# Expert tiles looked up by index, and the first items of two attentions moved into the stages before them

## The diff under test

- Tiles are ordered by layer instead of by expert: tile 0 of every expert, then tile 1 of every expert that has one, and so on. A used tile's number is a running count over 14 x 8 comparisons. Its expert and row are found by comparing that count with the 40 tile numbers on 40 partitions, and TensorE turns the two columns into a row.
- Products are stored in `slots_y` at the same row as their inputs in `slots_x`, so the list that mapped one to the other is gone. `slots_y` grows from 4480 to 16256 rows, and 16 transfers of 1016 rows fill it with zeros during a0, so that rows in front of and between the products hold numbers.
- An item's rows lie in the first layers, so its gather waits for the tiles up to that layer alone. The combination and the two normalisations of items 0 to 2 stand beside the last seven expert tiles, with the transpose of item 0 and its query projections among the last tiles.
- Item 0 of second cross attention has its context transpose, row transpose and first keys and values between the last down steps of f1. One bank of f1's sums changes from 5 to 7.
- TensorE does eight products of the identity before its first stage.

The diff, cut to its core:

```diff
+        tile_row=np.tile(LAYERS[:, None] * P + ROOM * np.arange(E), (P, 1, 1)).reshape(P, -1) * 1.0,
+        tile_far=(LAYERS[:, None] * P + ROOM * np.arange(E)).reshape(1, -1) - idle,
+        tile_expert=np.tile(np.arange(E), (P, len(LAYERS))) * 1.0,
+        tile_next=p[:, None] + 1.0, tile_idle=idle)
...
+        def keep_awake(n, bank):
+            for _ in range(n):
+                te.matmul(psum[:, bank, 0:P], ident, ident, start=True, stop=True)
...
+                if is_first(it):
+                    se.wait_ge(c_zero.sem, 1)
+                n = SLOTS // B
+                se.dma_start(slots_y[bass.ds(it * n, n), :].rearrange("r c -> (r c)").rearrange("(p f) -> p f", p=P),
+                             zeros.rearrange("p r c -> p (r c)")[:, 0:n * C // P]).then_inc(c_blank.sem, 16)
...
-            step(ve.tensor_tensor(cnt, next_slot, k["region"][0:S, :], ALU.subtract))
-            n = B * S // P
-            step(ve.tensor_tensor(over, cnt.unsqueeze(2).broadcast_to([S, E, n]),
-                                  k["steps"][0:S, :].unsqueeze(1).broadcast_to([S, E, n]), ALU.is_gt))
-            step(ve.tensor_reduce(nt, over, AX.X, ALU.add))
-            step(ve.tensor_tensor_scan(ntc, k["ones"][0:S, 0:E], nt, 0.0, ALU.mult, ALU.add))
-            step(ve.tensor_tensor(past, k["iota"][0:1, :].unsqueeze(2).broadcast_to([1, 40, E]),
-                                  ntc[0:1, :].unsqueeze(1).broadcast_to([1, 40, E]), ALU.is_ge))
-            step(ve.tensor_reduce(eidf, past, AX.X, ALU.add))
-            step(ve.tensor_tensor(past_nt, past, nt[0:1, :].unsqueeze(1).broadcast_to([1, 40, E]), ALU.mult))
-            step(ve.tensor_reduce(done_, past_nt, AX.X, ALU.add))
-            step(ve.tensor_tensor(row, k["iota"][0:1, :], done_, ALU.subtract))
-            step(ve.tensor_scalar(row, row, float(P), None, ALU.mult))
-            step(ve.scalar_tensor_tensor(row, eidf, float(ROOM), row, ALU.mult, ALU.add))
-            step(ve.tensor_copy(rowid[:, :], row))
-            step(ve.tensor_scalar(eidf, eidf, float(E - 1), None, ALU.min))
-            step(ve.tensor_copy(eid[:, :], eidf))
-            ve.tensor_copy(junk[:, word("vector")], eidf[:, 0:1]).then_inc(c_idx.sem, 1)
+            one = k["tile_next"][0:40, :]
+            step(ve.tensor_tensor(over.rearrange("s (i e) -> s i e", e=E),
+                                  next_slot.unsqueeze(1).broadcast_to([S, len(LAYERS), E]),
+                                  k["tile_row"][0:S, :].rearrange("s (i e) -> s i e", e=E), ALU.is_gt))
+            step(ve.tensor_tensor_scan(count, k["ones"][0:S, 0:n_], over, 0.0, ALU.mult, ALU.add))
+            step(ve.tensor_tensor(order, count, over, ALU.mult))
+            chain(ve.scalar_tensor_tensor(match[:, 0, :], order[0:40, :], one, k["tile_expert"][0:40, :],
+                                          ALU.is_equal, ALU.mult))
+            step(ve.scalar_tensor_tensor(match[:, 1, :], order[0:40, :], one, k["tile_far"][0:40, :],
+                                         ALU.is_equal, ALU.mult))
+            step(ve.tensor_reduce(found, match, AX.X, ALU.add))
+            ve.tensor_tensor(found[:, 1:2], found[:, 1:2], k["tile_idle"][0:40, :], ALU.add).then_inc(c_found.sem, 1)
+            ve.wait_ge(*c_turned(0))
+            ve.tensor_copy(eid_row[:, :], psum[0:1, 0, 0:80]).then_inc(c_idx.sem, 1)
+            ve.wait_ge(*c_idx(0))
+        def route_tensor():
+            te.wait_ge(*c_found(0))
+            for n in range(2):
+                ins = te.transpose(psum[0:1, 0, 40 * n:40 * n + 40], found[:, n:n + 1], ident[0:40, 0:40])
+            ins.then_inc(c_turned.sem, 1)
...
+            at = tile_row(j)
+            if is_item(j, 0):
+                se.wait_ge(*c_blank(0))
             se.wait_ge(*m_yg(j))
-            se.dma_start(slots_y[bass.ds(j * P, P), :], yg[:, r, :]).then_inc(m_st[r].sem, 16)
+            se.dma_start(slots_y[bass.ds(at, P), :], yg[:, r, :]).then_inc(m_st[r].sem, 16)
...
+                if is_item(it, TILES // R) and u < 2:
+                    if u == 0:
+                        te.wait_ge(*s_wa1(0))
+                    te.wait_ge(*m_gl(TILES - 2 + u))
+                    u_qproj(0, u, ring1.place("q%d" % u, 0))
                 j, r, turn_ = tile_of(it, u, 2)
                 if has(turn_, TILES // R):
                     m_down(j, r, turn_)
+                if is_item(it, TILES // R - 1) and u == R - 2:
+                    te.wait_ge(*m_gtv(TILES - 1))
+                    u_xtr(0, ring1.place("x", 0))
...
+            last = TILES // R - 1
             for u in range(R):
                 j, r, turn_ = tile_of(it, u, -1)
-                if has(turn_, TILES // R):
+                if is_item(it, last) or is_item(it, last - 1) and u >= R - 2:
+                    for j in {(0, R - 2): (-6, -5), (0, R - 1): (-4, -3), (1, 0): (-2, -1)}.get((it - last + 1, u), ()):
+                        m_weights(TILES + j, j % R, last)
+                elif has(turn_, TILES // R):
                     m_weights(j, r, turn_)
+                a1_front_vector(it - last, u)
...
+        def stored(b):
+            n = min(E * (((b + 1) * S - 1) // P + 1), TILES)
+            for r in range(R):
+                ge.wait_ge(*m_st[r]((n - 1 - r) // R))
 
         def gather(b):
 
-            if is_first(b):
-                for r in range(R):
-                    if m_st[r].due(TILES // R - 1):
-                        ge.wait_ge(*m_st[r](TILES // R - 1))
+            if isinstance(b, int) and b <= FRONT + 1:
+                stored(b if b <= FRONT else B - 1)
+                if b >= FRONT:
+                    ge.wait_ge(*c_cmb(b - 1))
...
-        def a1_front_vector():
-            combine(0)
-            rows1_statistics(0)
-            rows1_apply(0)
-            r1.scale(ve, 0)
-            combine(1)
-            rows1_again(0)
-            rows1_statistics(1)
-            rows1_apply_again(0)
-            rows1_apply(1)
-            r1.scale(ve, 1)
+        def a1_front_vector(it, u):
+            if is_item(it, -1) and u == R - 2:
+                combine(0)
+                rows1_statistics(0)
+            if is_item(it, -1) and u == R - 1:
+                rows1_apply(0)
+            if is_item(it, 0) and u == 0:
+                r1.scale(ve, 0)
+                combine(1)
+                rows1_statistics(1)
+            if is_item(it, 0) and u == 1:
+                rows1_again(0)
+                rows1_apply(1)
+            if is_item(it, 0) and u == 2:
+                rows1_apply_again(0)
+                r1.scale(ve, 1)
+            if is_item(it, 0) and u == 3:
+                rows1_again(1)
+                combine(2)
+                rows1_statistics(2)
+            if is_item(it, 0) and u == 4:
+                rows1_apply_again(1)
+            if is_item(it, 1) and u == 0:
+                rows1_apply(2)
 
         def a1_front_gpsimd():
-            gather(0)
-            gather(1)
+            for b in range(FRONT):
+                gather(b)
             nB.power(0)
+            nB.power(1)
             nC.power(0)
-            nB.power(1)
-            ge.wait_ge(*c_cmb(1))
-            gather(2)
             r1.bias(0)
+            nC.power(1)
+            nB.power(2)
             r1.bias(1)
...
+        def a2_front_tensor(q):
+            if q == 0:
+                te.wait_ge(*s_wa2(0))
+                transpose_ctx(0, ring2.place("ctx", 0))
+            if q == 1:
+                transpose_rows2(0, ring2.place("x", 0))
+            if q == 2:
+                x2.keys(0, 0, ring2.place("k0", 0))
+                x2.values(0, 0, ring2.place("v0", 0))
...
             f_1.scalar_ahead(g)
+            if last_group(g):
+                copy_ctx(0, ring2.bank("ctx"))
+                copy_rows2(0, ring2.bank("x"))
+                x2.copy_keys(0, 0, ring2.bank("k0"))
...
-                pipelined(eng, moe_vector, TILES // R, ahead=1, behind=1)
-                a1_front_vector()
-                pipelined(eng, a1_vector, B, ahead=2, behind=1, peel=3)
+                pipelined(eng, moe_vector, TILES // R, ahead=1, behind=1, peel=2)
+                pipelined(eng, a1_vector, B, ahead=1, behind=1, peel=3)
```

More of the change, by code:

```diff
@@ L100, in constants @@
     p = np.arange(P)
+    idle = E * ROOM + P * (p[:, None] - (TILES - IDLE)) * 1.0
     parts = dict(
@@ L124 @@
 SLOTS = E * ROOM + IDLE * P
+LAYERS = np.arange(B * S // P)
 UNROLL = 5
@@ L193, in program @@
         rows = dict(zip(ROWS, carve(first, *[(S, C)] * len(ROWS))))
-        w1e, w2e, b1e, b2e, zeros, w1r = carve(arena, (P, E, CB, F0), (P, E, F0 // P, C), (P, E, F0 // P), (P, E, C), (P, IDLE, C),
+        w1e, w2e, b1e, b2e, zeros, w1r = carve(arena, (P, E, CB, F0), (P, E, F0 // P, C), (P, E, F0 // P), (P, E, C), (P, 8, C),
                                              (P, UNROLL, CB, F0))
@@ L800, in program @@
         (eq, cand, oh1, oh2, lg2, prod, cm, m1, m2) = carve(work, *[(S, B, E)] * 6, *[(S, B)] * 3)
[L801 to L805, removed]
```

(92 more changed lines are left out.)

22 lines of the change are left out of this document (8 added, 14 removed).

## The computation

```python
# layer 0
x = x + cross_attention_16_heads_of_16(layernorm(x), ctx) @ Wo.T
logits = layernorm(x) @ router_w.T            # 8 experts, the two largest logits count
y_e = gelu(xn @ w1[e].T + b1[e]) @ w2[e].T + b2[e]
x = x + p1 * y_first + p2 * y_second
# layer 1, after a layernorm with affine weights
a = mha_self(x, x)                            # 16 heads of 32, causal mask after the softmax
x = x + a; x = x + gelu(ln(x) @ li2) @ li3    # feed-forward f1, hidden width 1024
a = mha_cross(x, ctx)                         # 16 heads of 32
x = x + a; x = x + gelu(ln(x) @ li2) @ li3    # feed-forward f2
x = x + gate * (relu(ln(x) @ w1) @ w2)        # dense feed-forward f3 with a gate from 8 logits
```

## Baseline

| what | value |
|---|---|
| median of 3 runs | 1424.54 us (1424.43 to 1429.02) |
| profiled execution | 1427.42 us, span 1425.6 us |
| PE busy | 1338.6 us, 94% |
| DVE busy | 871.6 us, 61% |
| ACT busy | 728.6 us, 51% |
| POOL busy | 386.2 us, 27% |
| DMA | 52.45 MB, HBM written 13.89 MB |
| chain that ended last | PE 60%, issue 18%, DVE 9%, POOL 8% |

### Its profile

One profiled execution on the slowest core, in us unless ns is written; L12 is line 12 of the kernel. 1 busy time (PEld: TensorE's weight loads), 2 busy tenths in 40 slices (PEclk: granted clock), 3 DMA queues, 4 the chain that ended last, 5 costly groups with the idle time before them and its releaser, 6 DMA issues.

```text
span 1425.6 us, 37956 instructions
## 1 busy us (share of the span) xinstructions
PE 1338.6 (94%) x11646; PEld 1015.3 (71%) x11647; DVE 871.6 (61%) x2370; ACT 728.6 (51%) x2349; POOL 386.2 (27%) x907
## 2 busy tenths in 40 slices
PE   6999999995999759999999989999999999999998
PEld 4777667674899747777766667777777776676666
DVE  6899999986323257777620158888888884223200
ACT  4666666662443337767741246666666665112211
POOL 0112221222000067777410114334343332001000
PEclk9999999996999969999999999999999999999999
DMA  4111111133622100000400000000000000000000
GB/s 109 48 48 53 33 53 47 53 104 102 188 94 70 56 30 21 19 13 19 163 6 1 6 6 13 7 11 8 8 11 5 11 1 1 0 1 1 13 13 26
DMA packets 42428, 52.45 MB, mean 37 GB/s; under 512 B 4681, under 2 KB 35129, under 8 KB 42233
## 3 DMA queue, kind: packets, MB, share of 16 engines
q1 hardware_dynamic: 39288, 44.25, 10.1%
q0 software_dynamic: 3072, 7.34, 1.7%
HBM read 37.69 MB, written 13.89 MB: 36 GB/s over the span
## 4 chain that ended last, share of the span: by engine, by line
PE 60%; issue 18%; DVE 9%; POOL 8%; ACT 2%; DMA 1%; DVEq 1%; POOLq 0%; SPq 0%; ACTq 0%
PE psum L389 9%; PE psum L1526 8%; PE psum L1505 7%; PE psum L358 6%; PE psum L436 5%; PE psum L948 4%; PE psum L970 4%; PE psum L417 4%; PE psum L448 4%; PE psum L430 3%; DVE nmax L365 2%; DVE work L404 2%; PE psum L1284 2%; PE psum L301 2%; POOL work L1066 2%
## 5 line engine op out<-in xcount | busy, mean ns | idle before, releaser
L374 ACT ACTIVATE wa<-psum,nmax 112x375 f32<-112x375 f32 x512 | 286.5, 574 | 124.2 <-DVE nmax L365 122.6
L365 DVE TENSOR_REDUCE nmax<-psum 112x2 f32<-112x750 f32 x256 | 229.7, 934 | 42.9 <-PE psum L358 40.2
L389 PE MATMUL psum<-const,wa 112*125 112x112 f32 x1536 | 239.2, 283 | 3.9 <-DVE work L404 2.4
L389 PEld LDWEIGHTS psum<-const,wa 112*125 112x125 f32 x1536 | 203.8, 190 | 40.2 <-issue 17.8
L404 DVE COPY work<-psum 125x448 f32<-125x448 f32 x256 | 156.7, 613 | 9.9 <-PE psum L389 9.9
L358 PE MATMUL psum<-work 32*112 32x375 f32 x1024 | 119.3, 519 | 5.4 <-issue 3.5
L417 PEld LDWEIGHTS psum<-work 125*32 125x32 f32 x3072 | 71.5, 110 | 69.9 <-issue 43.0
L1526 PE MATMUL psum<-arena 128*112 128x256 f32 x512 | 115.2, 384 | 0.8 <-ACT arena L1515 0.6
L1526 PEld LDWEIGHTS psum<-arena 128*112 128x112 f32 x512 | 91.0, 179 | 23.4 <-issue 2.3
L1517 ACT ACTIVATE arena<-psum,cols 128x448 f32<-128x448 f32 x64 | 39.9, 634 | 130.8 <-PE psum L1526 86.6
L374 ACT ACTIVATION_READ_ACCUMULATOR wa<-psum,nmax (+1 forms) x512 | 105.0, 205 | 0.0
(11 more groups left out here) (230 smaller groups left out, 2427.3 us busy)
## 6 DMA issues: line engine op xcount, KB each, us to landing
work<-slots_x SPq DMA_DIRECT2D x35, 128.0 KB, 2.0
slots_y<-work SPq DMA_DIRECT2D x35, 128.0 KB, 1.7
arena<-in_w1e SPq DMA_DIRECT2D x16, 256.0 KB, 2.7
arena<-in_w2e SPq DMA_DIRECT2D x16, 256.0 KB, 3.2
work<-in_ctxT SPq DMA_DIRECT2D x16, 187.5 KB, 2.4
work<-in_ctx SPq DMA_DIRECT2D x16, 187.5 KB
slots_x<-arena SPq DMA_DIRECT2D x8, 352.0 KB
wa<-in_a_li SPq DMA_DIRECT2D x2, 1024.0 KB, 5.7
```

The lines of the kernel that those rows point to most:

```text
L365: ve.tensor_reduce(nmax[:, 2 * p:2 * p + 2], psS[0:S, r:r + 2, 0:L], AX.X, ALU.max, negate=True).then_inc(self.mx.sem, 1)
L374: ae.activation(self.Pr[:, 2 * (p % 4) + i, :], psS[0:S, r, 0:L], ACT.Exp, bias=nmax[:, 2 * p + i:2 * p + i + 1], accum_out=sums[:, bass.d ...
L389: ins = te.transpose(bank[0:LK, i * S:(i + 1) * S], self.Pr[:, 4 * (g % 2) + r, kb * LK:(kb + 1) * LK], ident[0:S, 0:S])
```

## Measured

Run time went down by 1.7%.

The changed kernel took 1401.3 us (1400.45 to 1403.97, 4 runs) against 1424.49 us before (1424.28 to 1429.02, 4 runs). The ratio is 0.9829, with a 95% interval of 0.9813 to 0.9845: 23.2 us faster by the medians. The profiled execution took 1400.68 us, with a span of 1398.8 us.

The account below looks back on a forecast made before the run. The prediction took TensorE, 94% busy, to bound the kernel, with gains only at stage borders. Its terms, 21 + 4 + 2 + 2.5 + 0.5 - 2 = 28 us, gave 1397 us, with a range of 1389 to 1407 us.

Parts of the forecast that it names:

- The gap: Between experts' last down step and self attention's first scores: about 3.5 us of projections left, first scores 21 us sooner.
- The front's work: Beside the last expert tiles: its place in VectorE's order can delay a tile's sum or weight copy, about 1 us.
- The clock behind the gap: Start of self attention, clock 0.71 at 520 to 525 us: a TensorE that never stops gives back about 4 us.
- The routing chain: Routing before the experts: seven operations on wider tiles, a transpose and one copy, 4.5 to about 2.7 us, 2 us less.
- The second attention's front: Border of f1 and second cross attention: moving the front among the down steps gives about 2.5 us.
- The products at the start: Before TensorE's first stage: the eight products may give 0.5 us.
- The zero fill: First stage: 16.6 MB of zeros nearly double its traffic, at an expected cost of 1 us or less.
- its worst case: First stage: zeros delay each item's context load and scatter by 2.5 us, 40 us in all, 1437 us; slower 0.04.

## Looking back

### Why the prediction was right in its size, and which steps were not

The kernel became 23.2 us faster (1424.5 to 1401.3 us, ratio 0.9829, interval 0.9813 to 0.9845), where 1397 us and a gain of 28 us were forecast. The main cause is the border between experts and self attention. Between the last down step and the first scores lay 24.6 us, in which TensorE mostly waited for a chain of store, gather, combination and two normalisations; now it is 3.6 us, 21.0 us less. With the front of self attention and its gathers put back behind the last tile, and all the rest of the change kept, the gap was 25.2 us and the kernel took 1425.81 us, level with the kernel before, which took 1426.68 us when measured beside it. With only the gathers left early the gap was 18.4 us and the time 1420.6 us: about a third of the gap is store and gather, two thirds the arithmetic behind them.

- **The gap.** With the front beside the last tiles, 3.5 us of projections were to stay between last down step and first scores, 21 us less than before; 3.6 us stayed and 21.0 us came. In its content the 3.5 us was not right: it counted item 0's queries with keys and values, but what stayed is keys (1.77 us) and values (1.72 us) alone, and the two query projections, 1.04 us each, run ahead of the last two down steps. The front's work was to delay the expert stage by 1 us, and the stage grew by 1.0 us. From its first down step to the end of its last it takes 126.8 us in the kernel before, 126.9 us with the front put back behind the tiles and 127.7 us in the changed kernel.
- **The clock behind the gap.** The prediction gave 4 us to a TensorE that no longer cools down. This step failed, though the self attention stage did become 3.2 us shorter. The clock does fall in the changed kernel too, to 0.66 at 505 to 510 us. And holding the clock gained nothing: in the kernel with front and gathers put back, 68 unread products kept TensorE busy through the gap. Its granted clock stayed at 1.00 (2.4 GHz) until 525 us, and the first scores came 2.4 us closer to the last down step. Item 1's transpose then waited 4.18 us for its rows, and the total stayed at 1426.68 us beside 1427.03 us for the kernel before. The slow clock (0.50, which is 1.2 GHz) lay beside a wait. What the change removed is item 1's wait, since its rows too are normalised beside the tiles now. From item 0's scores to the first transpose of its probabilities the kernel before takes 7.0 us, with 2.14 us of waiting for item 1's rows and 1.64 us for the copy of their transpose; the changed kernel takes 3.9 us. From there to item 1's scores the two take 10.1 and 9.9 us. This cause is read from the traces and confirmed in part alone: with front and gathers put back 1.6 of the 3.2 us came back, with a wait of 1.62 us. The Trainium skill, "TensorE: Matmul & The Clock Gate", Part 1, says that the throttled state is the default and activity releases it; the trace agrees (1.00 while the products ran, 0.61 at 525 to 530 us, where TensorE had stood still for 4.18 us), but here releasing it bought nothing.
- **The routing chain.** It was to save 2 us by being shorter. It did shorten, from 4.5 us (350.16 to 354.66 us) to 2.9 us (353.83 to 356.70 us), but only 0.4 us reached TensorE. The missed step is the assumption that the first tile load waits for the indices alone. It also waits for the last scatters of rows, which in the changed kernel are under way until 358.0 us, 1.3 us after the indices are done.
- **The second attention's front.** Its transposes and first keys and values among f1's down steps were to save 2.5 us. 2.6 us came, and with this front put back behind the down steps that stretch was 2.5 us longer again. This step was right.
- **The products at the start.** The eight products of the identity were to give 0.5 us, and nothing came: the first attention scores start at 14.3 us in both kernels. Nor do these products make sure of the clock: in two traces of kernels that had them it was 0.94 and 0.89, and 0.95 and 0.88, in the first two stretches of 20 us.
- **The zero fill.** This is the term that was mis-sized: 1 us or less was forecast, and it cost 3.7 us. The prediction spread it evenly over 16 items, and its worst case was that every item is held up by 2.5 us. In the middle of the stage the fill is free: in every 20 us stretch from 100 to 280 us TensorE is as busy as before within 0.1 us, at 96 to 99 GB/s instead of 45 to 47. What costs is the end. The last two fills, issued at 301.7 and 303.2 us, meet a burst of expert weights, a bias load of 1 MB and the zeros for `slots_x`, and DMA stays busy until 316 instead of 312 us. GpSimd waits until 317.7 instead of 313.5 us for a scatter, TensorE behind it stops, and its clock falls to 0.50. With the last of the fills moved to the first item the kernel took 1397.94 us, 3.4 us less: GpSimd's wait ended only 1.0 us sooner, but the clock stayed at 1.00. The Trainium skill, "DMA: Bandwidth & Descriptors", section "Issuing engines are not separate DMA queues", says that transfers started by sync and by gpsimd end up on the same 16 engines and interleave. The trace agrees: with one fill less on SyncE's side a scatter issued by GpSimd landed 1.0 us sooner (316.7 instead of 317.7 us).

The account closes but for 0.7 us: 21.0 + 3.2 + 0.4 + 2.6 - 1.0 - 3.7 = 22.5 us, of 23.2 measured. The 5.5 us by which this sum falls short of the forecast 28 are the fill (2.7 us more than forecast), the routing (1.6 us less), the clock term (0.8 us less) and the start (0.5 us less), with 0.1 us back from the second front. That the forecast came out near the time is partly luck: the clock term was nearly the right number for another cause, and the 3.5 us of projections the right number for other work. What was not tried is the routing and the eight first products alone; for those two the verdict rests on the traces.

### What to carry to other kernels

Where a stage ends with a store that the next one gathers, order the work so that the next stage's first items are complete early, and put the whole front beside the last tiles: moving the gather alone gave 6.8 us of the gap, the arithmetic behind it 14.8 us. Before a shortened chain is counted as a gain, look for the second thing that its consumer waits for, here the last scatter. Bulk transfers with time to spare cost nothing here in steady state (96 to 99 GB/s) and 3.7 us where they met another burst (a DMA share of 0.90 to 1.02): look at the DMA share stretch by stretch, and keep them away from the stage's end.

### What the runs showed of the hardware that was not expected

A GpSimd wait that was 1.0 us shorter (316.7 instead of 317.7 us) made the kernel 3.4 us faster, because the granted clock stayed at 1.00 instead of falling to 0.70 and 0.50 in the stretches of 4 us at 316 and 320 us. The same matmuls came 1.0 us later behind the longer wait and 2.9 us later 9 us further on: a small wait more can cost several times its length. And behind the gap, a clock held at 1.00 by 68 unread products shortened 32 projections from 5.96 us (with 50 such products, after which the clock fell to 0.50) to 3.83 us without any gain in the total. What a low clock costs depends on what else is being waited for.

The clock at the start scatters too. With the same eight products ahead of it, GpSimd's row normalisation of the last items started at 307.9 us where the granted clock was 1.00 in the first 40 us, and at 310.6 us where it was 0.94 and 0.89: 2.7 us that belong to no edit. The granted clock in f2 and f3 does as well: 210.5 us from first to last up step at 1.00 throughout, 214.1 us where it was 0.83 and 0.91 in two stretches of 20 us. A difference of 3 us between two executions can come from the clock alone.
